# Last pass of a graph-network stack: products of two units in one run, gates in one piece

### What does this kernel compute?

```python
# L0 to L2: h = relu(layernorm(x)), x = x + (a term with adj @ h), three times
...
h = jnp.maximum(_layernorm(x, axis=-1), 0.0)          # 4096 x 64
# L3, the last pass over adj (4096 x 4096, fp32)
d_edge = d_node = diag(adj); A = adj - diag(adj)
node_support = concat([(A > 0) @ h, (A < 0) @ h], axis=1)
edge_output = gru_cell(node_support, h, w_ih_e, w_hh_e, b_ih_e, b_hh_e)
# gat(h, A, A, W, a):
hw = h @ W
h_plus, h_minus = (A > 0) @ hw, (A < 0) @ hw
e_plus  = leaky_relu(concat([h_plus, h_minus], axis=1) @ a, 0.2)
e_minus = leaky_relu(concat([h_minus, h_plus], axis=1) @ a, 0.2)
att = softmax(where(A > 0, e_plus, where(A < 0, e_minus, NEG_INF)), axis=1)
edge_support = att * A @ hw
node_output = gru_cell(edge_support, h, w_ih_n, w_hh_n, b_ih_n, b_hh_n)
return x + d_edge[:, None] * edge_output + d_node[:, None] * node_output
```

### What does the change do?

In TensorE's last pass the plain products of two units stand together, then the mask products of these two; all three kinds of gates of a block stand behind its last mask products. In the last block the plain products of the last unit stand behind the gates above. VectorE makes six pairs of masks ahead (it was four at the start), folds the masks, does d1 to d4 without a mask between, then masks 6 and 7, d5 and d6, masks 8 to 13, fold_rows, and masks 14 to 21. ScalarE saves the plain sums ahead of hT. The last block's first cell is finished behind fold_rows.

```diff
--- before.py
+++ after.py
@@ -482,43 +482,40 @@
             def pass2():
                 pe.wait_ge(rows_ready, 2 * NB - 1)
                 for b in range(NB - 1):
-                    for j in range(UN):
-                        if j == 0 and b > 0:
-                            pe.wait_ge(rows_folded, b)
-                        if b == 0 and j == UN - 1:
-                            pe.wait_ge(rows_ready, 2 * NB)
-                        plain_products(b * UN + j)
-                        if j == 0 and b > 0:
-                            gates_above(b - 1)
-                            attended_gates(b - 1)
-                        if j == 2:
-                            if b > 0:
-                                pe.wait_ge(t_ready, b)
-                            else:
-                                pe.wait_ge(rows_ready, 2 * NB)
-                                open_banks(4, 8)
-                            turn_h3(b, 0)
-                        if j == UN - 1:
-                            hidden_gates(b)
-                        mask_products(b * UN + j)
+                    k = b * UN
+                    plain_products(k)
+                    plain_products(k + 1)
+                    mask_products(k)
+                    mask_products(k + 1)
+                    plain_products(k + 2)
+                    if b == 0:
+                        pe.wait_ge(rows_ready, 2 * NB)
+                    plain_products(k + 3)
+                    if b > 0:
+                        pe.wait_ge(t_ready, b)
+                    else:
+                        open_banks(4, 8)
+                    turn_h3(b, 0)
+                    mask_products(k + 2)
+                    mask_products(k + 3)
+                    hidden_gates(b)
+                    attended_gates(b)
+                    gates_above(b)
                 last_block(NB - 1)
 
             def last_block(b):
                 k = b * UN
-                pe.wait_ge(rows_folded, b)
                 plain_products(k)
-                gates_above(b - 1)
-                attended_gates(b - 1)
+                plain_products(k + 1)
                 mask_products(k)
-                plain_products(k + 1)
                 mask_products(k + 1)
-                mask_products(k + 2)
+                plain_products(k + 2)
                 pe.wait_ge(t_ready, b)
                 turn_h3(b, 0)
+                mask_products(k + 2)
                 mask_products(k + 3)
                 hidden_gates(b)
                 gates_above(b)
-                plain_products(k + 2)
                 plain_products(k + 3)
                 attended_gates(b)
 
@@ -666,9 +663,10 @@
                         a3(b - 1, IT)
                         a4(b - 1, IT)
                     put_bias(b, G4, IT)
+                    if b < NB - 1:
+                        save_a(b)
                     save_hT(b, 0)
                     if b < NB - 1:
-                        save_a(b)
                         save_p(b)
                 save_p(NB - 1)
                 a1(NB - 1, G4, IT)
@@ -968,8 +966,6 @@
                 dve.scalar_tensor_tensor(RH[:, 0], TH[:, 0, :, 0:D], 1.0, G4[:, :, E_HN:E_HN + D], ALU.add, ALU.mult)
                 dve.drain()
                 dve.scalar_tensor_tensor(PN[:, 0], RH[:, 0], 0.5, G4[:, :, E_IN:E_IN + D], ALU.mult, ALU.add).then_inc(edge_pn_ready, 1)
-                dve.wait_ge(edge_n_ready, 1)
-                finish_cell(0, t)
 
             def last_node(v, t):
                 dve.wait_ge(r_ready, v + 1)
@@ -991,42 +987,36 @@
                 return dve.tensor_tensor(X[:, t, :], X[:, t, :], RH[:, k], ALU.add)
 
             def pass2():
-                for m in range(4):
-                    mask(m)
+                def masks(b, lo, hi):
+                    for m in range(b * UN * UC // 2 + lo, min(b * UN * UC // 2 + hi, PER * UC // 2)):
+                        mask(m)
+
+                masks(0, 0, 6)
                 tail2(NB - 1)
-                for k in range(PER):
-                    b, j = divmod(k, UN)
+                for b in range(NB):
                     t = slice((b - 1) * IT, b * IT)
-                    ahead = range(4 * (k + 1), min(4 * (k + 2), PER * UC // 2))
-                    for m in ahead[0:2]:
-                        mask(m)
-                        if b > 0 and j == 0 and m == ahead[0]:
-                            fold_masks(b - 1)
-                    if j == UN - 1 and b < NB - 1:
+                    if b > 0:
+                        fold_masks(b - 1)
+                        d1(b - 1, t, G4, IT)
+                        d2(b - 1, t, IT)
+                        d3(b - 1, G4, IT, False)
+                        d4(b - 1, G4, IT)
+                    masks(b, 6, 8)
+                    if b > 0:
+                        d5(b - 1, t, IT)
+                        d6(t, IT)
+                    masks(b, 8, 14)
+                    if b < NB - 1:
                         fold_rows(b)
-                    if b > 0:
-                        if j == 0:
-                            d1(b - 1, t, G4, IT)
-                        if j == 1:
-                            d2(b - 1, t, IT)
-                            d3(b - 1, G4, IT, False)
-                        if j == 2 and b < NB - 1:
-                            d5(b - 1, t, IT)
-                    for m in ahead[2:4]:
-                        mask(m)
-                    if b > 0:
-                        if j == 1:
-                            d4(b - 1, G4, IT)
-                        if j == 2:
-                            if b == NB - 1:
-                                d5(b - 1, t, IT)
-                            d6(t, IT)
+                    masks(b, 14, 22)
                 v, t = NB - 1, slice((NB - 1) * IT, NB * IT)
                 fold_masks(v)
                 d1(v, t, G4, IT)
                 d2(v, t, IT)
                 last_edge(t)
                 fold_rows(v)
+                dve.wait_ge(edge_n_ready, 1)
+                finish_cell(0, t)
                 d3(v, G4, IT, False)
                 last_node(v, t)
```

### What does the profiler show before the change?

The page is one execution under the profiler, slowest core; times in us unless marked ns, Lnnn a source line. Parts: engine busy times, 40 slices in busy tenths (PEclk is TensorE's granted clock), DMA queues, the critical chain, the costliest instruction groups (busy, mean ns, idle before and its releaser), DMA issues.

```text
span 603.5 us, 6483 instructions
## 1 busy us (share of the span) xinstructions
PE 567.5 (94%) x2282; PEld 250.0 (41%) x2282; DVE 394.6 (65%) x778; ACT 221.9 (37%) x348; POOL 19.8 (3%) x46
## 2 busy tenths in 40 slices
PE   0899999999999999999979999999999999999982
PEld 0344434444344443344325433445445445444530
DVE  5699999970579652466983034647676876867673
ACT  5999569494993810000000000033132221313222
POOL 0000000000000000000000000000010201011000
PEclk9999999999999999999979999999999999999987
DMA  8999897989993009999489995488898989886000
GB/s 331 427 364 409 336 385 293 380 344 376 371 430 160 1 1 370 428 429 419 160 310 429 428 430 219 167 305 343 312 340 314 346 319 343 329 296 264 1 9 9
DMA packets 13526, 179.97 MB, mean 298 GB/s; under 512 B 1584, under 2 KB 1712, under 8 KB 2864
## 3 DMA queue, kind: packets, MB, share of 16 engines
q1 hardware_dynamic: 13104, 178.45, 74.9%
q0 software_dynamic: 384, 1.05, 0.5%
HBM read 178.44 MB, written 1.05 MB: 297 GB/s over the span
## 4 chain that ended last, share of the span: by engine, by line
PE 75%; DVE 15%; ACT 5%; DMA 2%; issue 1%; DVEq 1%; POOL 0%; ACTq 0%; SPq 0%
PE PS L367 26%; PE PS L464 19%; PE PS L406 11%; PE PS L477 10%; DVE tally L790 8%; ACT H_buf L593 3%; PE PS L355 2%; DMA ring<-in_at 2%; PE PS L437 2%; ACT pos L604 1%; PE PS L444 1%; PE PS L324 1%; PE PS L327 1%; PE PS L452 1%; DVE tally L788 1%
## 5 line engine op out<-in xcount | busy, mean ns | idle before, releaser
L367 PE MATMUL PS<-ring,H_buf 128*128 128x512 f32 x512 | 225.7, 600 | 16.6 <-ACT H_buf L593 16.6
L367 PEld LDWEIGHTS PS<-ring,H_buf 128*128 128x128 f32 x512 | 97.4, 192 | 138.6 <-issue 136.2
L790 DVE SCALAR_TENSOR_TENSOR tally<-ring,tally 128x2048 bf16<-128x2048 f32 x56 | 128.4, 2292 | 4.5
L604 ACT ACTIVATE pos<-ring 128x2048 fp32r<-128x2048 f32 x64 | 122.3, 1911 | 5.1
L464 PE MATMUL PS<-ring,H_buf 128*64 128x512 f32 x512 | 118.6, 606 | 0.5 <-issue 0.5
L889 DVE TENSOR_SCALAR pos<-ring 128x1024 fp32r<-128x1024 f32 x128 | 81.7, 689 | 14.9 <-PE PS L477 11.3
L406 PE MATMUL PS<-ring,H_buf 128*64 128x512 f32 x384 | 87.0, 609 | 4.1 <-DMA ring<-in_at 4.1
L477 PE MATMUL PS<-pos,H3HL 128*128 128x512 f32 x256 | 67.7, 406 | 0.0
L464 PEld LDWEIGHTS PS<-ring,H_buf 128*64 128x64 f32 x512 | 34.4, 138 | 68.0 <-issue 67.9
L477 PEld LDWEIGHTS PS<-pos,H3HL 128*128 128x128 f32 x256 | 45.4, 188 | 23.1 <-issue 13.1
L609 ACT COPY saved<-PS 128x512 f32<-128x512 f32 x16 | 9.3, 580 | 115.3 <-PE PS L367 67.0
(11 more groups left out here) (121 smaller groups left out, 327.3 us busy)
## 6 DMA issues: line engine op xcount, KB each, us to landing
ring<-in_at SPq DMA_DIRECT2D x83, 2048.0 KB, 9.5
ring<-in_at SPq DMA_DIRECT2D x4, 512.0 KB, 7.5
out<-X POOLq DMA_DIRECT2D x8, 128.0 KB, 4.9
W<-in_weights SPq DMA_DIRECT2D x1, 980.0 KB, 14.4
X<-in_x SPq DMA_DIRECT2D x1, 768.0 KB, 6.0
X<-in_x SPq DMA_DIRECT2D x1, 256.0 KB, 3.6
T<-in_biases SPq DMA_DIRECT2D x1, 225.0 KB, 15.0
```

The costliest lines, as they stand in the source:

```text
L367: ins = pe.matmul(PS[:, bank, :], H_buf[:, u * UC + q, (0, D)[k - 1]:(2 * D, 3 * D)[k - 1]], ring[:, slot, q, :], start=first and q == 0, ...
L604: nc.scalar.activation(pos[:, 0:4, :], ring[:, uses[n][3], h * 4:h * 4 + 4, :], ACT.Sign, accum_out=sgn_col[:, 2 * n + h:2 * n + h + 1]).t ...
L790: ins = dve.scalar_tensor_tensor(tally4[:], A, 0.0, tally4[:], ALU.is_gt, ALU.add)
```

### What were the times without the change?

| | before |
|---|---|
| median of 3 runs | 605.57 us (604.26 to 752.52) |
| the profiled execution | 605.66 us, span 603.5 us |
| busy: TensorE, VectorE, ScalarE | 94%, 65%, 37% |
| last pass starts on TensorE | 377.19 us |
| one run of 8 mask products / one unit of plain products, in the chain | 2.04 us / 3.58 us |
| hidden_gates / gates_above / attended_gates in a middle block | 1.49 / 0.86 / 0.65 us |
| last block's first plain products start | 559.64 us |
| last block, TensorE waits for the masks' fold | 2.38 us, until 581.01 us |
| last tensor step on X ends | 599.96 us |
| granted TensorE clock 430 to 570 us, 580 to 585 us | 1.00, 0.73 |

### Faster or slower?

Run time stayed within half a per cent, up by 0.42%.

The changed kernel took 607.3 us (median of 7 runs, 606.57 to 608.16) against 605.5 us for the kernel before, measured beside it: a ratio of 1.0042, with an interval of 1.0027 to 1.0058. It is slower by about 2 us, where a gain of about 2.7 us had been forecast. The profiled execution has a span of 605.8 us.

What follows compares the result with a forecast made beforehand. TensorE, never pausing before, would wait on VectorE's string before each block's last gates. Block 0 +0.9, six blocks +1.8, last block -5.4 sum to -2.7 us: 602.9 us, 8 in 10 between 597 and 610.

Steps and rivals of the forecast that it cites:

- the gain turns into a loss in the middle blocks: Blocks after block 0: TensorE idles about 1.1 us before each block's last gates; block takes 26.25 us, not 25.0.
- 25.0 us of TensorE work: TensorE's own work per block falls from 25.96 us: pairs save about 0.7 us, joined gates 0.2.
- 8.3 us of string behind the sums: VectorE must reach the gates: rows crossed and folded 1.7 us, eight masks 4.8, mask fold 0.85, gates 0.93.
- joining the gates: TensorE, each block: running the gate products together saves 0.2 us.
- that loss over six blocks: The six blocks between block 0 and the last: 0.3 us lost in each, +1.8 us in the sum.
- block 0: First block of TensorE's last pass: ends about 0.9 us later, since it takes its gates in.
- the last block: End of TensorE's last pass: about 5.4 us less, from older gates, waits and low clock going.
- 1.5 us of older gates: Last block: the 1.5 us of gates from the block before are gone from it.
- 2.15 us of wait: Last block: masks are ready; its waits and the 2.4 us wait before the gates shrink to 0.2.
- 1.7 us of low clock: Last block: without the pause before the gates, the low clock behind it, some 1.7 us, should go.
- the end behind the last plain products: Last block: first edge cell, now behind the fold, and its tanh cost 0.6 us, counted in the 5.4.
- The rival of the forecast: TensorE: 1.1 us pauses halve the clock, costing 1.7 us in six blocks, about 613 us; no separate chance given.

### Why was the prediction wrong?

**The main cause.** The last block got 5.4 us shorter as forecast, but the seven blocks ahead of it got 6.9 us longer, where 2.7 had been forecast. The change shortened TensorE's work by 0.8 us a block, and at the same time put the gate products that need VectorE's fold of the masks' sums at the end of the block, behind a string of VectorE work that is longer than what TensorE has to do meanwhile. From the end of the plain sums (the products with the matrix itself, 478.90 us) to the end of the gates (487.37 us) a middle block took 8.47 us: save and fold of the rows 1.7, eight masks of about 0.61 each, 4.94, fold of the masks 0.9, gates 0.93. TensorE had 0.44 + 3.9 + 1.49 + 0.65 + 0.82 = 7.3 us to do in that time and waited 1.09 us. With two of the eight masks moved behind the fold, and nothing else changed, the block fell from 26.4 to 25.2 us (25.4 in two of six), and the kernel took 598.7 us instead of 607.3. With the pairs of units alone and the gates left in the next block it took 602.6 us, beside 606.5 for the kernel before on that chip. So the pairs pay. The gates' place at the end of the block does no harm by itself; with six masks ahead of the fold that only the next block needs, it takes the gain back and more.

**Right: the gain turns into a loss in the middle blocks.** The forecast had 25.0 us of TensorE work, 8.3 us of string behind the sums and a block of 26.25 us. Measured were 25.2, 8.5 and 26.4 us. (Of the 25.0, 0.2 us was to come from joining the gates; with the pairs alone TensorE's block was 25.22 us and with the gates joined 25.17, so joining them gave 0.05.) The mechanism was read correctly from the profile of before.

**Mis-sized: that loss over six blocks.** The forecast was 0.3 us each, 1.8 in all; it was 3.4 us. Four blocks lost about 0.44 us, since the string was 0.15 us longer than thought, and two (26.76 and 26.79 us) lost 0.8, as their masks ran slower beside GpSimd (last section). A difference of two nearly equal lengths, 26.25 - 25.96, grows by half when one of them is wrong by half a per cent.

**Wrong: block 0.** The forecast put it at 0.9 us more; it was 3.5 us more (30.18 against 26.69), and this is the step that failed most. The forecast named only the gates that block 0 takes in, and put the wait of ScalarE's save of the plain sums at nothing. These sums ended at 397.2 us. But ScalarE works in order, and ahead of that save in block 0 stands the copy of the gates' bias, which waits for TensorE to open the banks, and TensorE opens them behind the plain products: the copy ran from 398.06 for 1.67 us, and the save began at 399.75. In the kernel before the same order cost nothing: TensorE opened the banks ahead of the block's last plain products, the bias was copied by 395.85 us, and these sums ended at 400.35. With the save put ahead of the bias in block 0 alone, the block fell by 2.1 us to 28.09, and the kernel took 605.6 us. That is still 0.5 us above the forecast's block, about the 0.47 us that VectorE then idles until mask products free places in the masks' buffer. With that and the two masks moved behind the fold, block 0 took 27.24 us and the kernel 596.4.

**Right: the last block.** Forecast 5.4 us less, measured 5.38 less (34.94 against 40.32). Its wait of 2.38 us before the gates is 0.23, and TensorE ran at full clock until 595 us, where before it was at 0.58 and 0.56 of it from 582 to 586. The terms hold too: 1.5 us of older gates gone, 2.15 us of wait, 1.7 us of low clock (32 plain instructions took 8.74 us before and two runs of 16 take 3.58 each now). Pairs and mask waits gave a further 0.6 us, and the end behind the last plain products took 0.6 us more (9.88 us against 9.29), as counted.

**The rival of the forecast did not come.** It held that a pause of about 1.1 us in every block would drop TensorE's clock. Pauses of 1.09 to 1.63 us came in every block, and the granted clock stayed 1.00 from 397 to 410 us and in every stretch of 26 us from 410 to 566 us. In the kernel before, the pause of 2.38 us was followed by the low clock of 582 to 586 us; what a pause between these two lengths does stays open.

**The sum.** With +0.9 for block 0 and +1.8 for the six it gave -2.7 us; with the measured +3.5 and +3.4 it gives +1.5, beside the measured 1.8 us between the medians. The span shows +2.3 us, of which 0.8 lies before the pass.

**Why pairs gain.** A run of one kind ends less often: a pair of mask runs took 3.85 us in one piece, where two runs of 2.04 us took 4.08, and two units of plain products took 7.02 us, where two times 3.58 make 7.16. With two pairs of each, that makes 0.74 us a block, which is what the pairs alone gave (25.96 to 25.22 us). The Trainium skill, TensorEngine Tiling (Array Packing), Key Properties, says that changing the tiling mode drains TensorE. The traces fit this, as the plain products use 64 columns and the mask products 128. But the two kinds also differ in the type of their operands, and no run shows that the drain is the cost of the switch.

### What carries over to other kernels?

When work is moved to the end of a stage, add up every engine's string from the last event that all wait for (here the end of the plain sums) and compare; what the next stage only needs later (here two of its masks) belongs behind the step that this stage is waiting for. Walk the first round of a loop by itself, on every in-order engine: an item that always had slack, like a bias copy, may stand in front of one that has become urgent. A forecast gain that is the small difference of two long strings should carry a range for the sign.

### What did the runs show of the hardware that was not expected?

Masks on VectorE and selects on GpSimd (the steps that clear the matrix's diagonal in the ring) were slower when they ran at the same time. In the changed kernel GpSimd cleared the diagonal of one block while VectorE was between its jobs, and that of the next beside its masks (timeline, GpSimd and the masks of two blocks):

```profile
504.33 1.01 POOL L296 TENSOR_SCALAR_AFFINE_SELECT ring<-ring 128x128 f32<-128x128 f32 x4 [25.12 <-DMA ring<-in_at]
...
507.01 4.91 DVE L887 TENSOR_SCALAR pos<-ring 128x1024 fp32r<-128x1024 f32 x8
...
533.40 5.28 DVE L887 TENSOR_SCALAR pos<-ring 128x1024 fp32r<-128x1024 f32 x8
535.61 2.52 POOL L296 TENSOR_SCALAR_AFFINE_SELECT ring<-ring 128x128 f32<-128x128 f32 x4 [29.75 <-DMA ring<-in_at]
```

Four selects took 1.01 us alone and 2.52 beside the masks, and the eight masks 5.28 us instead of 4.91. These 0.37 us went straight into the block, since VectorE was on the chain: 26.76 us against 26.4. The Trainium skill, SBUF — State Buffer, Who interferes with whom, says that a tensor_scalar may enter a mode that takes the port pair shared with GpSimd, and that the second to come is then blocked until the first is done. The trace shows a price on both sides, but a small one for VectorE: no mask took more than 0.80 us, where 0.69 is usual. No run moved the selects on purpose, so the cause is read from overlap. The overlap does come and go between the runs, and the price with it: in block 1 two masks took 1.29 us in the changed kernel, where the selects (1.10 us) had ended ahead of them, and 1.41 us with the save put ahead of the bias, where the selects (1.84 us) ran beside them.
